# Layer 3 of a four-layer gated block: the router and the later batch steps issued one round later, with constant products in the last chain

## The chip, the cores and the metric

The kernel runs on one core of one Trainium2 chip. The metric is the device time of an execution in microseconds; the median of three runs is compared.

## What is computed

Four layers act on x, four batches of 256 tokens with 128 features. Each layer is an attention on a context and a feed-forward part, both added to x behind a gate. The change lies in layer 3 alone:

```python
x = x + tanh(g_xattn[3]) * L3_xattn(ctx, layernorm(x))   # latent attention: 8 heads of 64, keys of context and latents
x = x + tanh(g_ffn[3]) * L3_ffn(layernorm(x))

def L3_ffn(x):                                # E, D, R, K = 8, 128, 32, 2
    topv, topi = top_k(x @ gate_w, 2)
    w = softmax(topv)
    s = silu(einsum('bnd,edr->bner', x, Wu)) * einsum('bnd,edr->bner', x, Wv)
    Y = einsum('bner,erd->bned', s, Wo)
    return einsum('bnkd,bnk->bnd', take_along_axis(Y, topi[..., None], 2), w)
```

## The kernel before

The program is written engine by engine: TensorE (PE), VectorE (DVE), ScalarE (ACT), GpSimd (POOL) and SyncE (SP) each have one list of instructions, executed in order, and semaphores join them. Layer 3 runs in rounds. A batch has 16 units of attention (a head and half of the batch's 256 queries), so there are 64 units and ROUNDS3 = 32 rounds of two units each, and behind them TAIL3 = 12 more rounds in which only finishing steps are left.

In round r TensorE issues the score products of units 2r and 2r + 1 (line 1816), the turned probabilities of round r - 1 (line 1764) and the weighing of round r - 2 (line 1830). VectorE takes the minimum of each unit's scores (line 1224) and copies one turned unit of the round before (line 1230); ScalarE does the exponentials (line 796), copies the other turned unit (line 803) and, in even rounds, rounds the next chunk of keys and queries (line 786), whose rest GpSimd computes (line 728). A unit's scores wait for the exponential of the same bank's last unit.

Between these stand the finishing steps of each batch b. The function `_batch3(r, behind)` says which batch has its step "behind" in round r: the one with r = 9 + 8b + behind. So each step comes once in eight rounds, and batch 3's steps fall into rounds 33 and later. The steps, by the word the prediction uses for them:

- spread sums (behind 0, line 1845): TensorE spreads the reciprocals of the softmax sums over two banks, ScalarE copies them (line 746), VectorE scales the attention rows (line 1247);
- output product (behind 1, line 1858), then VectorE's update of x and its statistics (behind 2, lines 1252 to 1261) and GpSimd's root (line 711);
- normed rows (behind 3, line 1272), turned by TensorE (line 1866) and copied by ScalarE (behind 4, line 821);
- router (line 1874) and even uv product (behind 4) and odd uv product (behind 5), both line 1882; the two are the tiles 2b and 2b + 1 of the batch;
- VectorE's part of the router (behind 5, lines 1289 to 1302), ScalarE's tanh (behind 5 and 6, line 827) and the exponential of the router's difference (behind 6, line 833);
- gate: two VectorE instructions for each tile (lines 1311 and 1313, behind 6 and 7), and the coefficients, six small ones (lines 1320 to 1325, behind 6); GpSimd multiplies the rows of a tile by them (line 720, the s rows in `Sx`);
- the turn of s (behind 8, line 1889), ScalarE's copy of it (line 746), the y3 product (behind 9, line 1897) and VectorE's last update of x (behind 10, line 1266), after which SyncE stores the batch.

All small results of TensorE go through two PSUM banks in turn. The list MISC, written by `_plan_misc` (line 127), fixes their order, and `room(name)` makes TensorE wait until the result two places back has been read by its engine:

```python
i = AT[name]
if i >= 2:
    emptied(pe, MISC[i - 2][0])
return MB[i % 2]
```

`keep_busy(n, bank)` (line 1681) issues n products of a constant tile of ones with itself into a bank that nobody reads (line 1684). Each fp32 product shows as two records in the trace.

Of the kernel before, what the change touches and what calls it, by code (L numbers as in the profile page):

```python
# [34 lines left out]
ACT = mybir.ActivationFunctionType  # L35
# [51 lines left out]
ROUNDS3, TAIL3 = N3 // 2, 12  # L87
# [8 lines left out]
def _plan_misc():  # L96
# [32 lines left out]
    for r in range(ROUNDS3 + TAIL3):  # L129
        for behind, names in ((0, "rb.0 rb.1"), (1, "wo3"), (3, "ln9"), (4, "router3 uv.0"), (5, "uv.1"), (8, "sT"),  # L130
                              (9, "y3")):
            b = _batch3(r, behind)
            for name in names.split() if b is not None else ():
                name, _, t = name.partition(".")
                m.append((f"{name}.{2 * b + int(t)}" if t else f"{name}.{b}", "A" if name in ("rb", "ln9", "sT") else "V"))
# [8 lines left out]
def build(nc, I, out):  # L144
    with ExitStack() as ctx:
# [229 lines left out]
        def rows_of(b):  # L375

            return slice(S * b, S * b + S)
# [213 lines left out]
        def _(pool):  # L591
# [139 lines left out]
            for r in range(ROUNDS3 + TAIL3):  # L731
                if r % 2 == 0 and r // 2 + 1 < ROUNDS3 // 2:
                    rest_of_chunk(r // 2 + 1)
                if _batch3(r, 2) is not None:
                    root(_batch3(r, 2))
                for k in range(2):
                    if _batch3(r, 6 + k) is not None:
                        expert_rows(2 * _batch3(r, 6 + k) + k)
# [3 lines left out]
        def _(act):  # L742
# [62 lines left out]
            def finished_batch(r):  # L805
# [7 lines left out]
                b = _batch3(r, 8)  # L813
# [5 lines left out]
                if b is not None:  # L819
                    bank = filled(act, f"ln9.{b}")  # L820
                    nc.scalar.activation(xnT[:, rows_of(b)], bank[:, 0:S], ACT.Copy).then_inc(misc_emptied_a, 1)
                for k in range(2):
                    b = _batch3(r, 5 + k)
                    if b is not None:
                        act.wait_ge(out_read, GROUPS[3] + b + 1)
                        bank = filled(act, f"uv.{2 * b + k}")
                        nc.scalar.activation(spread[:, 0, rows_of(k)], bank[:, 0:S], ACT.Tanh, scale=0.5) \
                            .then_inc(silu3, 1)
                b = _batch3(r, 6)
                if b is not None:  # L830
                    act.wait_ge(router_in, 2 + b + 1)
                    c = slice(2 * b, 2 * b + 2)
                    nc.scalar.activation(rw[:, 1, c], rw[:, 0, c], ACT.Exp).then_inc(router_exp, 1)

# [237 lines left out]
        def _(dve):  # L1072
# [159 lines left out]
            def finished_batch(r):  # L1232

                b = _batch3(r, -1)
# [28 lines left out]
                b = _batch3(r, 10)  # L1263
# [10 lines left out]
                b = _batch3(r, 5)  # L1274
                if b is not None:
                    latent_router(b)
                b = _batch3(r, 6)
                if b is not None:
                    latent_gate(2 * b)
                    latent_coefficients(b)  # L1280
                b = _batch3(r, 7)
                if b is not None:
                    latent_gate(2 * b + 1)
# [389 lines left out]
        def _(pe):  # L1673
# [176 lines left out]
            def finished_batch(r):  # L1850

                b = _batch3(r, 1)
                if b is not None:
                    bank = room(f"wo3.{b}")
# [7 lines left out]
                if b is not None:  # L1862
                    bank = room(f"ln9.{b}")
# [4 lines left out]
                b = _batch3(r, 4)  # L1868
                if b is not None:
                    bank = room(f"router3.{b}")  # L1870
# [6 lines left out]
                for k in range(2):  # L1877
                    b = _batch3(r, 4 + k)
# [5 lines left out]
                b = _batch3(r, 8)  # L1884
                if b is not None:
                    bank = room(f"sT.{b}")
# [4 lines left out]
                b = _batch3(r, 9)  # L1891
                if b is not None:
                    bank = room(f"y3.{b}")
# [341 lines left out]
```

## Time and profile before

| what | value |
|---|---|
| median of 3 runs | 757.82 us (752.92 to 759.09) |
| profiled execution, its own time | 757.12 us |
| its span in the trace | 754.3 us |
| busy in the span | PE 689.9 us (91%), DVE 528.5 (70%), ACT 415.9 (55%), POOL 200.6 (27%) |

The 2.8 us between the profiled execution's own time and its span lie around the program. The busy shares are averages over all four layers. Times in the trace count from the span's start, and layer 3's rounds begin at 598.64 us.

### The profile page before, as it was taken

Reading aid. Unit: us, or ns where it says so; the run is one execution under the profiler, and the core shown is the slowest. Engines: PE = TensorE matmul, PEld = TensorE weight load, DVE = VectorE, ACT = ScalarE, POOL = GpSimd, SP = SyncE. Lnnn points to the kernel's source line nnn. Section 1 sums busy time; section 2 is a strip of 40 time slices with the busy share of each in tenths; the row PEclk is TensorE's granted clock in tenths of the full one; section 3 lists DMA queues with packets and bytes.
Section 4 is the critical chain, followed back from the end, with each engine's and each line's share of the span. In section 5 each row is a group of like instructions: output and inputs, shape, how many; then the busy total and the mean of one; then the engine's idle time right before and its main releaser. Section 6 shows DMA issues by size and latency. Waiting matters only on the chain.

```text
span 754.3 us, 13869 instructions
## 1 busy us (share of the span) xinstructions
PE 689.9 (91%) x4642; PEld 549.7 (73%) x4642; DVE 528.5 (70%) x1560; ACT 415.9 (55%) x905; POOL 200.6 (27%) x230
## 2 busy tenths in 40 slices
PE   7878999999999999989889999898999999999984
PEld 5567989887777787777779998676753467676763
DVE  7354778867899976478589998548857456666553
ACT  3455868367666664333135655387635476566640
POOL 3213222342344531110210000127723423222301
PEclk9597999989999999999999999989999999999997
DMA  4897998573422000000060001015222000000000
GB/s 133 262 303 221 278 308 276 166 196 110 164 89 87 3 0 29 1 1 1 1 195 2 1 2 62 31 34 179 83 60 53 0 2 1 1 10 1 9 2 14
DMA packets 45409, 63.60 MB, mean 84 GB/s; under 512 B 6146, under 2 KB 26714, under 8 KB 44186
## 3 DMA queue, kind: packets, MB, share of 16 engines
q1 hardware_dynamic: 45338, 62.72, 27.4%
q8 instruction: 37, 0.61, 0.4%
q14 instruction: 34, 0.28, 0.1%
HBM read 44.28 MB, written 16.32 MB: 80 GB/s over the span
## 4 chain that ended last, share of the span: by engine, by line
PE 56%; DVE 18%; DMA 8%; issue 7%; ACT 7%; SPq 2%; POOL 2%; DVEq 0%; POOLq 0%; ACTq 0%
PE ps L1783 7%; PE ps L1934 7%; PE ps L1935 6%; PE ps L1936 6%; DMA relpos<-arenaB 5%; PE ps L1764 5%; PE ps L1816 3%; PE ps L1684 3%; PE ps L1830 2%; DVE PT L1166 2%; DVE Sx L1154 2%; DVE hl L1442 2%; DMA arenaB<-relpos 1%; PE ps L1749 1%; DVE smin L1224 1%
## 5 line engine op out<-in xcount | busy, mean ns | idle before, releaser
L769 ACT ACTIVATE PR<-Sx,smin 128x256 f32<-128x256 f32 (+1 forms) x264 | 102.2, 447 | 59.0 <-DVE smin L1154 57.8
L1783 PE MATMUL ps<-v,PT 128*128 128x96 f32 x768 | 105.9, 284 | 6.0 <-DVE PT L1166 6.0
L1783 PEld LDWEIGHTS ps<-v,PT 128*128 128x128 f32 x768 | 99.1, 202 | 9.5 <-DVE PT L1166 9.1
L1764 PE MATMUL ps<-in_front,PR 128*128 128x128 f32 x656 | 99.1, 283 | 3.7 <-ACT PR L769 2.9
L1764 PEld LDWEIGHTS ps<-in_front,PR 128*128 128x128 f32 x656 | 75.8, 145 | 17.8 <-issue 11.3
L645 POOL TENSOR_TENSOR wl<-ring,wh 128x256 fp32r<-128x256 f32 x64 | 57.4, 902 | 78.9 <-ACT wh L881 78.9
L1684 PEld LDWEIGHTS ps<-ones 128*128 128x128 f32 x568 | 70.2, 201 | 3.4 <-issue 1.8
L1684 PE MATMUL ps<-ones 128*128 128x128 f32 x568 | 71.4, 284 | 1.0 <-POOL ones L593 1.0
L1224 DVE TENSOR_REDUCE smin<-ps 128x1 f32<-128x512 f32 x64 | 41.2, 685 | 43.2 <-PE ps L1816 43.1
L796 ACT ACTIVATE PR<-ps,smin 128x512 f32<-128x512 f32 x64 | 43.4, 683 | 48.9 <-DVE smin L1224 39.9
L1166 DVE COPY PT<-ps 128x512 f32<-128x512 f32 x100 | 68.7, 687 | 2.3 <-PE ps L1764 1.9
L1934 PE MATMUL ps<-xh,wh 128*128 128x512 f32 x160 | 65.3, 408 | 3.0 <-ACT PT L932 2.3
L1936 PE MATMUL ps<-xh,wl 128*128 128x512 f32 x160 | 64.7, 404 | 0.0
L1935 PE MATMUL ps<-xl,wh 128*128 128x512 f32 x160 | 64.6, 404 | 0.0
L918 ACT ACTIVATE hh<-PR 128x512 fp32r<-128x512 f32 x64 | 40.4, 632 | 42.8 <-PE ps L1936 34.4
L1154 DVE CUSTOM_DVE_ANT_0 Sx<-ps,arenaB 128x128 f32<-128x128 f32 (+1 forms) x128 | 39.2, 354 | 34.6 <-PE ps L1749 21.6
L614 POOL TENSOR_TENSOR rstd<-veps,mhalf 128x4 f32<-128x4 f32 x16 | 16.5, 1029 | 170.4 <-DVE veps L1092 170.4
L1442 DVE TENSOR_TENSOR hl<-PR,hh 128x512 fp32r<-128x512 f32 x64 | 53.9, 843 | 9.8 <-ACT hh L918 9.0
L1434 DVE SCALAR_TENSOR_TENSOR PR<-ps,in_hb,sg 128x512 f32<-128x512 f32 x64 | 47.9, 749 | 11.7 <-ACT sg L909 7.6
L637 POOL TENSOR_SCALAR_AFFINE_SELECT arenaB<-arenaB 128x256 f32<-128x256 f32 (+1 forms) x48 | 23.3, 487 | 79.0 <-DMA arenaB<-relpos 79.0
L909 ACT ACTIVATE sg<-ps,in_hb 128x512 f32<-128x512 f32 x64 | 43.3, 677 | 1.1 <-PE ps L1936 1.0
L662 POOL TENSOR_TENSOR xnT<-xnT,Sx 128x512 f32<-128x512 f32 x24 | 35.1, 1465 | 30.9 <-DVE Sx L1419 30.7
(316 smaller groups left out, 1397.6 us busy)
## 6 DMA issues: line engine op xcount, KB each, us to landing
relpos<-arenaB SPq DMA_DIRECT2D x48, 256.0 KB, 4.5
arenaB<-relpos SPq DMA_DIRECT2D x48, 256.0 KB, 4.5
arenaA<-cwd SPq DMA_DIRECT2D x16, 512.0 KB, 5.4
ring<-in_f_dram SPq DMA_DIRECT2D x24, 256.0 KB, 4.0
arenaA<-qpd SPq DMA_DIRECT2D x24, 192.0 KB
arenaA<-kpd SPq DMA_DIRECT2D x24, 192.0 KB
ring<-in_g_dram SPq DMA_DIRECT2D x16, 128.0 KB, 2.8
qpd<-ring SPq DMA_DIRECT2D x8, 192.0 KB, 2.9
```

The lines of the kernel that those rows point to most:

```text
L645: nc.gpsimd.tensor_tensor(wl[:, s, a:a + PIECE], ring[:, s, a:a + PIECE], wh[:, s, a:a + PIECE].bitcast(F32), ALU.subtract).then_inc(m["w_ ...
L769: ins = nc.scalar.activation(PR[:, u % 2, k * w:(k + 1) * w], Sx[:, u % 2, k * w:(k + 1) * w], ACT.Exp, bias=smin[:, u % 2, k:k + 1], scal ...
L1154: ins = nc.vector.tensor_tensor_reduce(Sx[:, u % 2, k * w:(k + 1) * w], SC[u % 2][:, k * w:(k + 1) * w], added, 1.0, 3e38, ALU.add, ALU.mi ...
L1166: nc.vector.tensor_copy(PT[:, u % 2, :], TP[u % 2]).then_inc(probsT_copied["V"], 1)
L1224: nc.vector.tensor_reduce(smin[:, u % 2, 0:1], SC[u % 2], AX.X, ALU.min).then_inc(min_ready, 1)
L1442: nc.vector.tensor_tensor(hl[:, k, :], PR[:, k, :], hh[:, k, :].bitcast(F32), ALU.subtract) \
L1684: nc.tensor.matmul(bank[:, 0:P], ones[:], ones[:], start=True, stop=True)
L1764: ins = nc.tensor.transpose(TP[u % 2][:, P * k:P * k + P], PR[:, u % 2, P * k:P * k + P], ident[:])
L1783: ins = nc.tensor.matmul(OB[grp % 2][:, 9 * hh:9 * hh + WIDE], pt, v9[:, a:a + WIDE], start=(jt == 0), stop=(jt == last))
L1934: nc.tensor.matmul(out, wh[:, w, at:at + P], xs_hi, start=start, stop=False)
L1935: nc.tensor.matmul(out, wh[:, w, at:at + P], xs_lo, start=False, stop=False)
L1936: return nc.tensor.matmul(out, wl[:, w, at:at + P], xs_hi, start=False, stop=stop)
```

## The change

The router's product and all later steps are issued one round later: router and even uv product behind 5, odd uv behind 6, VectorE's router behind 6, tanh behind 6 and 7, even gate and coefficients behind 7, odd gate behind 8 (now ahead of all other finishing steps of its round), s rows behind 7 and 8, the turn of s behind 9, y3 behind 10, the last update behind 11. TAIL3 grows to 13. ScalarE's exponential of the router now stands ahead of the tanh of its round; for the last batch it is issued a round earlier than for the others, and the coefficients stand ahead of the last batch's even gate. From round 33 on, TensorE issues constant products ahead of each finishing step: 6, 9, 3, 12 and 3.

```diff
-ROUNDS3, TAIL3 = N3 // 2, 12
+ROUNDS3, TAIL3 = N3 // 2, 13
...
-        for behind, names in ((0, "rb.0 rb.1"), (1, "wo3"), (3, "ln9"), (4, "router3 uv.0"), (5, "uv.1"), (8, "sT"),
-                              (9, "y3")):
+        for behind, names in ((0, "rb.0 rb.1"), (1, "wo3"), (3, "ln9"), (5, "router3 uv.0"), (6, "uv.1"), (9, "sT"),
+                              (10, "y3")):
...
-                    if _batch3(r, 6 + k) is not None:
-                        expert_rows(2 * _batch3(r, 6 + k) + k)
+                    if _batch3(r, 7 + k) is not None:
+                        expert_rows(2 * _batch3(r, 7 + k) + k)
...
-                b = _batch3(r, 8)
+                b = _batch3(r, 9)
                 if b is not None:
                     if b >= 1:
                         filled(act, f"y3.{b - 1}")
...
+                for behind in (6, 7):
+                    b = _batch3(r, behind)
+                    if b is not None and (b == NB - 1) == (behind == 6):
+                        act.wait_ge(router_in, 2 + b + 1)
+                        c = slice(2 * b, 2 * b + 2)
+                        nc.scalar.activation(rw[:, 1, c], rw[:, 0, c], ACT.Exp).then_inc(router_exp, 1)
                 for k in range(2):
-                    b = _batch3(r, 5 + k)
+                    b = _batch3(r, 6 + k)
...
             def finished_batch(r):
 
+                b = _batch3(r, 8)
+                if b is not None:
+                    latent_gate(2 * b + 1)
                 b = _batch3(r, -1)
...
-                b = _batch3(r, 5)
+                b = _batch3(r, 6)
                 if b is not None:
                     latent_router(b)
-                b = _batch3(r, 6)
-                if b is not None:
-                    latent_gate(2 * b)
-                    latent_coefficients(b)
                 b = _batch3(r, 7)
                 if b is not None:
-                    latent_gate(2 * b + 1)
+                    if b == NB - 1:
+                        latent_coefficients(b)
+                    latent_gate(2 * b)
+                    if b < NB - 1:
+                        latent_coefficients(b)
...
+                last = r >= ROUNDS3 + 1
                 b = _batch3(r, 1)
                 if b is not None:
+                    keep_busy(6 if last else 0, SC[0])
                     bank = room(f"wo3.{b}")
...
+                    keep_busy(9 if last else 0, SC[0])
                     bank = room(f"ln9.{b}")
...
-                b = _batch3(r, 4)
+                b = _batch3(r, 5)
                 if b is not None:
+                    keep_busy(3 if last else 0, SC[0])
                     bank = room(f"router3.{b}")
...
-                b = _batch3(r, 8)
+                b = _batch3(r, 9)
                 if b is not None:
+                    keep_busy(12 if last else 0, SC[0])
                     bank = room(f"sT.{b}")
...
-                b = _batch3(r, 9)
+                b = _batch3(r, 10)
                 if b is not None:
+                    keep_busy(3 if last else 0, SC[0])
                     bank = room(f"y3.{b}")
```

The first place is VectorE around rounds 23 to 25, where batch 1's gates and coefficients stand beside batch 2's minima. `rw`, `oh` and `cw` are the coefficients, `smin` the minima, `qkf` with `ps` a gate, `rinv` the reciprocal of batch 2's sums and `sg` its scaled rows. Before, from the coefficients on, which stand behind the even gate:

```order
L1320 TENSOR_SCALAR rw<-rw 128x2
L1321 RECIPROCAL rw<-rw 128x2
L1322 TENSOR_TENSOR rw<-rw 128x2
L1323 TENSOR_TENSOR oh<-oh,rw 128x16
L1324 TENSOR_TENSOR oh<-oh,rw 128x16
L1325 TENSOR_TENSOR cw<-oh 128x16
L1224 TENSOR_REDUCE smin<-ps 128x1 x2
L1230 COPY qkf<-ps 128x512
L1239 RECIPROCAL rinv<-sums 128x16
L1311 SCALAR_TENSOR_TENSOR qkf<-qkf,ps 128x256
L1313 TENSOR_TENSOR qkf<-ps,qkf 128x256
```

And in the changed kernel, where the reciprocal and the even gate stand just ahead of these rows:

```order
L1323 TENSOR_SCALAR rw<-rw 128x2
L1324 RECIPROCAL rw<-rw 128x2
L1325 TENSOR_TENSOR rw<-rw 128x2
L1326 TENSOR_TENSOR oh<-oh,rw 128x16
L1327 TENSOR_TENSOR oh<-oh,rw 128x16
L1328 TENSOR_TENSOR cw<-oh 128x16
L1224 TENSOR_REDUCE smin<-ps 128x1 x2
L1230 COPY PT<-ps 128x512
L1314 SCALAR_TENSOR_TENSOR qkf<-qkf,ps 128x256
L1316 TENSOR_TENSOR qkf<-ps,qkf 128x256
L1250 TENSOR_TENSOR sg<-ps,qkf 128x512 x2
```

The minima behind the coefficients were those of round 24 and are now those of round 25, and the odd gate now stands in round 25, directly ahead of the scaled rows.

The second place is TensorE from batch 3's spread sums (`rinv`) to the end. `sg` marks the output product, `xn` the turned rows, `in_wr` the router, `in_front,Sx` the turn of s, `arenaA,Sx` the y3 product, and `ones` the constant products. Before:

```order
L1845 MATMUL ps<-in_front,rinv 64x128 x16
L1830 MATMUL ps<-qkf,arenaB 64x128 x8
L1889 MATMUL ps<-in_front,Sx 128x128 x4
L1858 MATMUL ps<-arenaA,sg 128x128 x8
L1897 MATMUL ps<-arenaA,Sx 128x128 x4
L1866 MATMUL ps<-in_front,xn 128x128 x2
L1874 MATMUL ps<-in_wr,xnT 128x8 x2
L1882 MATMUL ps<-arenaA,xnT 128x512 x2
```

In the changed kernel, from the six constant products ahead of the output product on:

```order
L1687 MATMUL ps<-ones 128x128 x6
L1863 MATMUL ps<-arenaA,sg 128x128 x8
L1687 MATMUL ps<-ones 128x128 x12
L1897 MATMUL ps<-in_front,Sx 128x128 x4
L1687 MATMUL ps<-ones 128x128 x3
L1906 MATMUL ps<-arenaA,Sx 128x128 x4
L1687 MATMUL ps<-ones 128x128 x9
L1872 MATMUL ps<-in_front,xn 128x128 x2
L1687 MATMUL ps<-ones 128x128 x3
L1881 MATMUL ps<-in_wr,xnT 128x8 x2
L1889 MATMUL ps<-arenaA,xnT 128x512 x2
L1687 MATMUL ps<-ones 128x128 x12
```

Batch 2's turn of s went from ahead of batch 3's output product to behind it, and 24 of the constant products stand between that product and batch 3's turned rows; the condition r >= 33 holds for batch 2's last two steps as well.

## Rows read from the trace of the kernel before

**Rows 1.** TensorE's timeline, rounds 19 to 27: start, us, line, operation, records, idle before.

```profile
671.88 0.50 PE L1816 MATMUL ps<-kh,qh 64*128 64x512 f32 x2
...
674.82 0.78 PE L1816 MATMUL ps<-kh,qh 64*128 64x512 f32 x2
...
679.10 0.51 PE L1816 MATMUL ps<-kh,qh 64*128 64x512 f32 x2
...
683.18 0.58 PE L1874 MATMUL ps<-in_wr,xnT 128*128 128x8 f32 x4 [1.06 <-ACT xnT L821]
...
684.65 0.50 PE L1816 MATMUL ps<-kh,qh 64*128 64x512 f32 x2
...
688.73 0.50 PE L1816 MATMUL ps<-kh,qh 64*128 64x512 f32 x2
...
691.67 0.77 PE L1816 MATMUL ps<-kh,qh 64*128 64x512 f32 x2
...
695.41 1.07 PE L1816 MATMUL ps<-kh,qh 64*128 64x512 f32 x2 [0.46 <-ACT PR L796]
...
697.90 1.97 PE L1845 MATMUL ps<-in_front,rinv 128*64 128x128 f32 x32
...
700.67 0.66 PE L1889 MATMUL ps<-in_front,Sx 128*128 128x128 f32 x4
...
701.26 0.50 PE L1816 MATMUL ps<-kh,qh 64*128 64x512 f32 x2
...
706.09 1.06 PE L1897 MATMUL ps<-arenaA,Sx 128*128 128x128 f32 x8
...
707.07 0.50 PE L1816 MATMUL ps<-kh,qh 64*128 64x512 f32 x2
```

**Rows 2.** VectorE's timeline in rounds 23 and 24.

```profile
689.72 1.29 DVE L1224 TENSOR_REDUCE smin<-ps 128x1 f32<-128x512 f32 x2 [0.85 <-PE ps L1816]
...
690.93 0.68 DVE L1230 COPY PT<-ps 128x512 f32<-128x512 f32 x1
...
691.52 0.41 DVE L1311 SCALAR_TENSOR_TENSOR qkf<-qkf,ps 128x256 f32<-128x256 f32 x1
...
692.78 0.17 DVE L1320 TENSOR_SCALAR rw<-rw 128x2 f32<-128x2 f32 x1 [0.38 <-ACT rw L833]
...
693.77 1.28 DVE L1224 TENSOR_REDUCE smin<-ps 128x1 f32<-128x512 f32 x2
```

**Rows 3.** Timeline from the last copy to the last product.

```profile
728.96 0.68 DVE L1230 COPY qkf<-ps 128x512 f32<-128x512 f32 x1
...
730.12 0.42 DVE L1313 TENSOR_TENSOR qkf<-ps,qkf 128x256 f32<-128x256 f32 x1
...
734.21 2.02 PE L1858 MATMUL ps<-arenaA,sg 128*128 128x128 f32 x16 [0.92 <-DVE sg L1247]
...
739.00 0.49 PE L1866 MATMUL ps<-in_front,xn 128*128 128x128 f32 x2 [1.88 <-DVE xn L1272]
...
740.68 0.18 DVE L1289 COPY lg<-ps 128x16 f32<-128x16 f32 x1 [1.57 <-PE ps L1874]
...
741.85 0.26 DVE L1302 TENSOR_TENSOR oh<-in_iota,lixf 128x16 f32<-128x16 f32 x2
...
746.82 0.62 POOL L720 TENSOR_TENSOR Sx<-qkf,cw 128x256 f32<-128x256 f32 x1 [0.29 <-DVE qkf L1313]
...
747.58 1.08 PE L1889 MATMUL ps<-in_front,Sx 128*128 128x128 f32 x4 [3.42 <-POOL Sx L720]
...
749.51 2.05 PE L1897 MATMUL ps<-arenaA,Sx 128*128 128x128 f32 x8 [0.84 <-ACT Sx L746]
```

**Rows 4.** Windows: us, busy of PE, PEld, DVE, ACT, POOL; granted clock; DMA; GB/s.

```profile
734.21:739.00 4.79, 2.92 (x24) 2.75 (x25) 2.23 (x9) 0.00 (x0) 0.70 (x1) 1.00 0.00 0
...
740.50:744.30 3.80, 3.66 (x6) 1.07 (x5) 2.14 (x13) 0.43 (x2) 0.00 (x0) 0.55 0.00 0
```

**Rows 5.** TensorE's timeline in layer 2's end, fourteen constant products in a row.

```profile
544.43 3.29 PE L1684 MATMUL ps<-ones 128*128 128x128 f32 x28
```

More of the change, by code:

```diff
@@ L828, in finished_batch @@
                             .then_inc(silu3, 1)
-                b = _batch3(r, 6)
-                if b is not None:
-                    act.wait_ge(router_in, 2 + b + 1)
-                    c = slice(2 * b, 2 * b + 2)
-                    nc.scalar.activation(rw[:, 1, c], rw[:, 0, c], ACT.Exp).then_inc(router_exp, 1)
             def latent_attention():
@@ L1262, in finished_batch @@
                         .then_inc(variance_ready, 1)
-                b = _batch3(r, 10)
+                b = _batch3(r, 11)
                 if b is not None:
@@ L1273, in finished_batch @@
                                                 ALU.subtract, ALU.mult).then_inc(rows_normed, 1)
-                b = _batch3(r, 5)
+                b = _batch3(r, 6)
                 if b is not None:
                     latent_router(b)
-                b = _batch3(r, 6)
-                if b is not None:
-                    latent_gate(2 * b)
-                    latent_coefficients(b)
                 b = _batch3(r, 7)
                 if b is not None:
-                    latent_gate(2 * b + 1)
+                    if b == NB - 1:
[3 more added lines that the diff above has]
+                        latent_coefficients(b)
             def latent_router(b):
@@ L1877, in finished_batch @@
                 for k in range(2):
-                    b = _batch3(r, 4 + k)
+                    b = _batch3(r, 5 + k)
                     if b is not None:
```

## The prediction

> **What bounds the kernel now.** The diff touches only layer 3, the last 155 us, so I read that stretch alone: first the order of TensorE's work, then what VectorE does beside it, then the tail behind the last round, then the granted clock.
>
> TensorE paces the rounds. Round 19 starts its score products at 671.88, round 20 at 674.82, rounds 21 to 27 at 679.10, 684.65, 688.73, 691.67, 695.41, 701.26 and 707.07 [rows 1]. A round with nothing of a finished batch in it takes 2.94 us (19 to 20, 23 to 24). Eight rounds, with one batch's whole finish among them, take 707.07 - 671.88 = 35.19 us. Two places hold stalls. In round 21 the router's products start at 683.18 after 1.06 us of waiting for ScalarE's copy of the turned rows, which stands behind the same round's exponentials. In rounds 24 and 25 TensorE waits for ScalarE's exponentials (0.46 us in front of 695.41, and slow scores behind it). VectorE shows why: in round 23 it does the minima (689.72), a copy (690.93), a gate (691.52), waits 0.38 us, does the coefficients (692.78), and the next round's minima start only at 693.77 [rows 2], 2.1 us after that round's scores began instead of 0.99 us (688.73 to 689.72).
>
> Behind the last round there is one chain. Batch 3's output product starts at 734.21, its turned rows at 739.00, its router's logits are read at 740.68, the s rows are turned at 747.58, and the last product starts at 749.51 [rows 3]. The clock was full (1.00) from 734.21 to 739, with TensorE busy 2.92 of 4.79 us, and 0.55 from 740.5 to 744.3 [rows 4]; the last turn and product took 1.08 and 2.05 us, where the same product took 1.06 us at 706.09 [rows 1, 3]. So the tail's products run at 1.2 GHz and cost double.
>
> **The change part by part.** No arithmetic goes; the s rows, gates, router and so on are only issued elsewhere, and 48 constant products come in. SP's queue keeps its order. The pieces' prices, from [rows 1]: router with the even uv product 684.65 - 683.18 = 1.47 us; the odd uv product 4.08 - 2.94 = 1.14; turning s 701.26 - 700.67 = 0.59; the y3 product 707.07 - 706.09 = 0.98; the output product 5.81 - 2.94 - 0.98 = 1.89; half of the spread sums 0.90.
>
> *Term A, the eight rounds of a batch.* Round by round, before and after:
> Round 19: 2.94 to about 4.3. It gets y3 (0.98), and y3's bank is now the one two places back, the output product's, which VectorE empties behind minima and copy: 0.99 + 1.21 + 0.59 + about 0.45 for the update (the gate's half took 0.42 [rows 3]) = 3.3 us into the round, so 0.4 us of waiting. Round 20: 4.28 to 4.2; the wait for the normed rows stays. Round 21: 5.55 to 3.0, router gone and its stall with it; a round later the copy is long done. Round 22: 4.08 to 2.94 + 1.47 = 4.41. Round 23: 2.94 to 4.08. Round 24: 3.74 to 2.94, as the coefficients now delay the minima of round 25, not of 24.
> Round 25: 5.85 to 6.6. Here is the new wait. The second half of the spread sums needs the bank of the odd uv product, and that is emptied by the odd gate, which the change puts into this very round, behind its minima and copy. VectorE in round 24: 0.99 to the minima, 1.21, 0.59, 0.2 for a reciprocal, a gate at 692.78 - 0.38 - 691.52 = 0.88, coefficients 0.99: the minima of round 25 start 4.9 us after round 24 began, so 1.95 into round 25; 1.21 + 0.59 + 0.88 more end the odd gate at 4.65. The second half could start at about 3.0 (2.49 to the spread sums at 697.90, a little less without the slow scores, plus 0.90). Stall about 1.65; then 0.90 and the weighing at 0.97, so 6.6. Queued behind the stalled product on TensorE are the weighing and all of round 26; VectorE waits for that weighing. Bounds of this wait: 0 if the gate comes in time, 2.5 if its tanh or the coefficients' exponential is late too. I take 1.65, for it adds up from rows. Round 26: 5.81 to 2.94 + 1.89 + 0.59 = 5.42.
> The sum is 4.3 + 4.2 + 3.0 + 4.4 + 4.1 + 2.95 + 6.6 + 5.4 = 34.95, against 35.19: -0.2, twice (rounds 13 to 20 and 21 to 28): **-0.4 us**.
>
> *Term B, rounds 29 and 30*, the last batch but one: as rounds 21 and 22, -2.55 + 0.33 = **-2.2 us**. What was pushed out lands behind the rounds.
>
> *Term C, from round 31 to batch 3's output product.* Before, VectorE did the last copy (728.96), a reciprocal and the odd gate (ends 730.54), and the output product followed that gate by 3.67 us [rows 3]. Now the even gate (0.88) and the coefficients (0.99) stand between copy and odd gate, and the second half of the spread sums waits for it. **+1.9 us** (bounds +0.5, if part of it hides under the odd uv product now in round 31, and +2.5). The six constant products in front fit into the wait for VectorE's scaled rows.
>
> *Term D, from there to the turned rows.* Before 739.00 - 734.21 = 4.79. Now TensorE has, in order: the output product 1.89; twelve constant products; the turn of batch 2's s; its y3 product; nine more; then batch 3's rows. Fourteen constant products took 3.29 us [rows 5], 0.235 each at most, so 2.8 and 2.1; the turn to the y3 product is 747.58 to 749.51 = 1.93 less 0.49 for the full clock, 1.45 (three products lie under ScalarE's copy in it); y3 0.98. Sum 9.2. VectorE's statistics and GpSimd's root hid in the 4.79 before and hide easily in 9.2. **+4.45 us**. The twelve and nine were meant for waits, but in front of batch 2's s and behind y3 there is no wait as long.
>
> *Term E, from the turned rows to the end.* Before, 8.58 us to the turn of s. Now the logits are read at 740.68 - 739.00 = 1.68 and the router's part ends 742.11 - 740.68 = 1.43 later; the exponential no longer queues behind two tanh, so the coefficients (0.99) follow at once, then two gates (1.76), 0.2 to GpSimd's rows and 747.58 - 746.82 = 0.76 behind their start: 6.8. That is -1.8. The uv products at full clock are done before they are asked for. The turn to y3 gives 0.45, y3 itself 2.05 - 1.06 = 1.0. **-3.25 us**, -1.1 if the clock falls as before.
>
> Sum: -0.4 - 2.2 + 1.9 + 4.45 - 3.25 = +0.5. The profiled execution took 757.12 us (span 754.3 and 2.8 around it); that gives 757.6. The median shown, 757.82, is 0.7 above that execution, so on its scale it would be 758.3; I keep 757.7.
>
> One rule bears on E. In [rows 4] the granted clock fell after a stretch in which TensorE was busy 61%. The Trainium skill, page "TensorE: Matmul & The Clock Gate", section "What's actually happening", says that throttled is the default state and activity releases it. With constant products in every gap the rule gives E its full -3.25; no row here shows this tail filled up.
>
> **The rivals.**
> *No bank wait (faster).* If the odd gate ends before the second half of the spread sums wants its bank, round 25 is 5.0 and A gains 1.65 twice more: 757.7 - 3.3 = 754.4. For it: VectorE's idle 0.38 us in [rows 2] goes as the exponential moves up. Against it: minima and copy stand ahead of the gate in its queue.
> *The clock falls anyway (slower).* Somewhere between 734 and 740 the clock drops as it did before, since the second half of the spread sums now leaves TensorE idle for 1.65 us. If it falls behind the turned rows, E is -1.1: 759.8. If it falls ahead of the 24 products, they cost 5.5 us more (their 5.6 doubles, as y3 does), the turn and y3 1.5 more: 759.8 + 7 = 766.8. It decides from the point where [rows 4]'s second line would stand ahead of 739.
> *The products hide (faster).* If the last batch's normed rows come later than the nine products, D shrinks; by the statistics chain that fits in 4.79 it can't by more than 1 us: 756.7. I count it into the forecast.
>
> **How the numbers follow.** Forecast 0.62, no bank wait 0.2, clock falling late 0.13, early 0.05. A measurement of this kernel tells about 1% (7.6 us) from no change; only the early fall reaches that, and the runs shown spread over 6 us themselves. Faster by over 1%: 0.04 (two rivals' gains with a low run); slower: 0.07; within: 0.89. The range takes in 754.4 and 759.8 with a microsecond or so of spread: 753.3 to 761.2; the forecast's own is 756 to 759.5.
>
> **What would show it.** Right: no router stall behind rounds 13, 21 and 29; TensorE idle for 1 to 2 us in the middle of the spread sums of rounds 17, 25 and 33, released by VectorE's gate; 9 us between batch 3's output product and its turned rows, filled with constant products; 6.8 us from there to the turn of s; granted clock near 1.00 to the end. Wrong: spread sums without a gap, a tail shorter by over 2 us, or a clock near 0.5 in it.

## The result, and the profile after

| kernel | median | range, runs | ratio to before, 95% interval | layer 3 in the profiled execution |
|---|---|---|---|---|
| before | 756.37 us | 752.92 to 759.09, 11 | | 155.66 us |
| changed | 761.65 us | 755.53 to 765.58, 11 | 1.0073 [1.0051, 1.0096] | 161.35 us |

The change makes the kernel slower, by 0.73%, some 5.3 us. The forecast was 757.7 us, practically no change, with a range up to 761.2; the median lies above it. "Layer 3" is the time from the first score product of round 0 to the end of the span; it grew by 5.69 us in the profiled executions, about what the medians lost. The changed kernel's profiled execution (765.58 us, span 763.8) is its slowest of the eleven: its layers ahead of layer 3, which the change doesn't touch, took 602.45 us instead of 598.64. So all comparisons below are made inside layer 3.

Where the 5.69 us stand, by the five terms of the prediction (stages read from TensorE's timelines of the two kernels):

| term | stage | before | after | difference | predicted |
|---|---|---|---|---|---|
| A | rounds 13 to 28 | 70.39 | 75.18 | +4.79 | -0.4 |
| B | rounds 29 and 30 | 9.62 | 7.68 | -1.94 | -2.2 |
| C | round 31 to batch 3's output product | 10.30 | 12.38 | +2.08 | +1.9 |
| D | output product to turned rows | 4.79 | 8.96 | +4.17 | +4.45 |
| E | turned rows to the end | 15.30 | 11.89 | -3.41 | -3.25 |

Four terms are right to 0.3 us. The miss, 5.19 us, is in term A, and 4.8 us of it are in two rounds, 17 and 25. TensorE's timeline of the changed kernel answers to [rows 1]; the columns are start, us, engine and line, operation, records, and in brackets the idle time ahead with its releaser:

```profile
691.47 0.61 PE L1881 MATMUL ps<-in_wr,xnT 128*128 128x8 f32 x4
...
700.00 0.78 PE L1819 MATMUL ps<-kh,qh 64*128 64x512 f32 x2
...
702.20 1.09 PE L1848 MATMUL ps<-in_front,rinv 128*64 128x128 f32 x16
705.62 1.97 PE L1848 MATMUL ps<-in_front,rinv 128*64 128x128 f32 x16 [2.33 <-DVE qkf L1316]
707.37 1.68 PE L1833 MATMUL ps<-qkf,arenaB 128*64 128x128 f32 x16
708.98 0.51 PE L1819 MATMUL ps<-kh,qh 64*128 64x512 f32 x2
...
714.35 0.50 PE L1819 MATMUL ps<-kh,qh 64*128 64x512 f32 x2
...
717.69 1.16 PE L1906 MATMUL ps<-arenaA,Sx 128*128 128x128 f32 x8 [0.32 <-DVE x L1255]
718.78 0.50 PE L1819 MATMUL ps<-kh,qh 64*128 64x512 f32 x2
```

The router's wait is gone (691.47, no bracket; 1.06 us before). Round 25 begins at 700.00 and round 26 at 708.98: 8.98 us, where 6.6 were predicted and 5.85 stood before. In its middle is the predicted gap, released by the odd gate (line 1316), but it is 2.33 us long instead of 1.65. And behind the gap the second half of the spread sums has a row of 1.97 us where the first half has one of 1.09; from its start to the weighing are 707.37 - 705.62 = 1.75 us, and the weighing takes 708.98 - 707.37 = 1.61 where it takes 1.0 elsewhere. Round 17 is the same to 0.02 us (9.00, gap 2.34).

VectorE's timeline answers to [rows 2]:

```profile
698.05 1.29 DVE L1224 TENSOR_REDUCE smin<-ps 128x1 f32<-128x512 f32 x2 [0.85 <-PE ps L1819]
699.26 0.68 DVE L1230 COPY qkf<-ps 128x512 f32<-128x512 f32 x1
...
700.84 0.17 DVE L1323 TENSOR_SCALAR rw<-rw 128x2 f32<-128x2 f32 x1
...
701.73 1.25 DVE L1328 TENSOR_TENSOR cw<-oh 128x16 f32<-128x16 f32 x1
702.90 1.28 DVE L1224 TENSOR_REDUCE smin<-ps 128x1 f32<-128x512 f32 x2
...
704.70 0.40 DVE L1314 SCALAR_TENSOR_TENSOR qkf<-qkf,ps 128x256 f32<-128x256 f32 x1
705.14 0.42 DVE L1316 TENSOR_TENSOR qkf<-ps,qkf 128x256 f32<-128x256 f32 x1
```

The row to look at is 701.73: the last of the six coefficient instructions, on 128 by 16 numbers, takes 1.25 us. Grouped by form, this line has "x4 | 0.7, 175" in the kernel before (busy us, mean ns) and here

```profile
L1328 DVE TENSOR_TENSOR cw<-oh 128x16 f32<-128x16 f32 x4 | 2.9, 713 | 0.1
```

that is, two of the four, in the rounds 16 and 24, are seven times as long. GpSimd's timeline says what stood beside it:

```profile
701.68 1.27 POOL L728 TENSOR_TENSOR kl<-arenaA,kh 128x512 fp32r<-128x512 f32 x1 [7.00 <-ACT kh L786]
```

Before, GpSimd had nothing to do beside the coefficients: it stood idle for 2.78 us until the last of them gave it its next work.

```profile
693.93 0.62 POOL L720 TENSOR_TENSOR Sx<-qkf,cw 128x256 f32<-128x256 f32 x1 [2.78 <-DVE cw L1325]
```

Now GpSimd began the rest of the next heads' keys at 701.68, 0.05 us ahead, and ended at 702.95; VectorE's small instruction ended at 702.98. The coefficients took 702.90 - 700.84 = 2.06 us instead of the 0.99 of before, and everything behind them on VectorE (minima, copy, odd gate) came that much later. The reason lies in the rounds' numbers: a step behind 6 falls into an odd round (15, 23), one behind 7 into an even round (16, 24), and GpSimd computes the rest of a chunk in even rounds, up to 28. So batches 2 and 3, whose coefficients stand behind that, don't meet it.

The tail answers to [rows 3]: first TensorE, then two rows of VectorE on the chain.

```profile
742.95 2.02 PE L1863 MATMUL ps<-arenaA,sg 128*128 128x128 f32 x16
744.81 2.84 PE L1687 MATMUL ps<-ones 128*128 128x128 f32 x24
747.49 0.60 PE L1897 MATMUL ps<-in_front,Sx 128*128 128x128 f32 x4
...
749.90 2.17 PE L1687 MATMUL ps<-ones 128*128 128x128 f32 x18
751.91 0.38 PE L1872 MATMUL ps<-in_front,xn 128*128 128x128 f32 x2
...
755.09 2.84 PE L1687 MATMUL ps<-ones 128*128 128x128 f32 x24
758.42 0.63 PE L1897 MATMUL ps<-in_front,Sx 128*128 128x128 f32 x4 [0.49 <-POOL Sx L720]
...
759.89 1.13 PE L1906 MATMUL ps<-arenaA,Sx 128*128 128x128 f32 x8 [0.17 <-ACT Sx L746]
```

```profile
753.47 0.17 DVE L1292 COPY lg<-ps 128x16 f32<-128x16 f32 x1 [2.38 <-PE ps L1881]
...
757.07 0.42 DVE L1316 TENSOR_TENSOR qkf<-ps,qkf 128x256 f32<-128x256 f32 x1
```

Twelve and nine constant products (24 and 18 records) stand between output product and turned rows and cost 2.68 and 2.01 us; the last product takes 1.13 us instead of 2.05. The windows (us, busy time and instructions of PE, PEld, DVE, ACT, POOL; granted clock; DMA share and GB/s) answer to [rows 4]:

```profile
705.62:707.55 1.93, 1.93 (x18) 1.93 (x20) 0.00 (x0) 0.60 (x1) 0.61 (x1) 0.50 0.00 0
...
742.95:752.00 9.05, 8.88 (x78) 8.72 (x78) 2.36 (x9) 0.60 (x1) 0.70 (x1) 1.00 0.06 16
751.91:763.80 11.89, 8.45 (x60) 6.92 (x58) 4.16 (x22) 1.95 (x5) 1.23 (x2) 0.98 0.05 13
```

So the tail keeps its full clock (1.00 and 0.98), as forecast. The clock was low somewhere else: at 0.50, which is 1.2 GHz, directly behind the 2.33 us gap in round 25.

### The profile page after: what moved, and what is told of

Read it like the earlier page. It is cut to its first block, busy times and chain, and to the rows that moved or that the text cites. A ratio compares the mean times of both kernels' runs of the same rounds, so it can differ in the third digit from the quotient of the medians.

```text
span 763.8 us, 14061 instructions
## 1 busy us (share of the span) xinstructions
PE 698.2 (91%) x4738; PEld 560.2 (73%) x4738; DVE 530.5 (69%) x1560; ACT 416.0 (54%) x905; POOL 200.3 (26%) x230
## 4 chain that ended last, share of the span: by engine, by line
PE 57%; DVE 19%; DMA 7%; issue 7%; ACT 5%; SPq 2%; POOL 2%; DVEq 0%; POOLq 0%; ACTq 0%
PE ps L1786 7%; PE ps L1943 6%; PE ps L1945 6%; PE ps L1944 6%; PE ps L1767 5%; DMA relpos<-arenaB 4%; PE ps L1687 4%; PE ps L1819 4%; PE ps L1833 3%; DVE PT L1166 2%; DMA arenaB<-relpos 2%; DVE Sx L1154 2%; DVE hl L1445 1%; PE ps L1752 1%; DVE smin L1224 1%
## 5 line engine op out<-in xcount | busy, mean ns | idle before, releaser
L1687 PEld LDWEIGHTS ps<-ones 128*128 128x128 f32 x664 | 82.9, 202 | 4.0 <-issue 2.4
L1687 PE MATMUL ps<-ones 128*128 128x128 f32 x664 | 84.6, 285 | 1.0 <-POOL ones L593 1.0
L1154 DVE CUSTOM_DVE_ANT_0 Sx<-ps,in_maskf 128x128 f32<-128x128 f32 (+1 forms) x128 | 39.2, 354 | 6.9 <-PE ps L1752 4.6
```

The source lines that it names most:

```text
L1154: ins = nc.vector.tensor_tensor_reduce(Sx[:, u % 2, k * w:(k + 1) * w], SC[u % 2][:, k * w:(k + 1) * w], added, 1.0, 3e38, ALU.add, ALU.mi ...
L1687: nc.tensor.matmul(bank[:, 0:P], ones[:], ones[:], start=True, stop=True)
```

## The experiments

The theory after these readings: rounds 17 and 25 are long because the second half of the spread sums waits for the bank that the odd gate empties, that gate being late by the coefficient instruction beside GpSimd, and because the clock halves behind that gap. The rivals: the rounds are long for another reason; the constant products, or the later steps, carry the gain or the loss at the end.

All ratios are to the kernel before, run on the same chip in the same comparison (medians of before: 756.60, 31 runs, for the first four kernels; 757.48, 31 runs, for the next four; 757.84, 13 runs, for the last). Where an interval holds 1, the times alone show no difference from the kernel before; what is read then is layer 3 of one profiled execution of each kernel.

**The odd gate a round earlier.** Behind the coefficients in the round of the even gate:

```diff
-                b = _batch3(r, 8)
-                if b is not None:
-                    latent_gate(2 * b + 1)
                 b = _batch3(r, -1)
...
                     if b < NB - 1:
                         latent_coefficients(b)
+                    latent_gate(2 * b + 1)
```

> The odd gate goes back one round, behind the coefficients; all else as in the changed kernel. If the bank of the odd uv product is what holds the second half of the spread sums in rounds 17 and 25, TensorE's 2.34 us of idle there falls below 0.9 us, the second half takes about 0.9 us instead of 1.8, round 17 lasts 6.0 to 6.4 us instead of 9.00, and layer 3 (first score product to the end of the span, 161.35 in the changed kernel, 155.66 before) comes to 155 to 156.5. Rival, the wait comes from elsewhere (the scaled rows, ScalarE's copies) and the loss sits in the tail's constant products: round 17 stays near 9 us and layer 3 within 1 us of 161.35.

755.85 us, ratio 1.0015 [0.9986, 1.0043]; layer 3 156.11 us. Rounds 17 and 25 are 5.71 and 5.72 us, shorter than expected, the rounds behind them 6.03. The row of the second half in round 17:

```profile
661.16 1.09 PE L1846 MATMUL ps<-in_front,rinv 128*64 128x128 f32 x16 [0.54 <-DVE qkf L1314]
```

The gap shrinks from 2.34 to 0.54 us, still released by the odd gate, and the half takes 1.09 us again. One small step of VectorE's order was worth 5.24 us of layer 3. The bank wait is the place; what made it so long is still open here. The last coefficient instruction of round 16 is as slow as in the changed kernel, and the loss is gone all the same, because TensorE no longer waits for as much behind it:

```profile
659.07 1.25 DVE L1326 TENSOR_TENSOR cw<-oh 128x16 f32<-128x16 f32 x1
```

**Constant products in the gap.** Ten between the two halves of the spread sums of batches 1 and 2, in columns of the attention bank that nobody reads then:

```diff
                 for s in range(2):
+                    if s == 1 and b in (1, 2):
+                        keep_busy(10, OB[1][:, 384:512])
                     bank = room(f"rb.{2 * b + s}")
```

> Ten constant products between the two halves of the spread sums of rounds 17 and 25, into a part of a bank that the weighing behind them starts anew. If the second half and the weighing run at half clock because TensorE stood idle in front of them, they take 0.9 and 1.0 us again instead of 1.76 and 1.62, the granted clock stays at 1.00, round 17 falls from 9.00 to about 7.5, and layer 3 from 161.35 to about 158.4. Rival, the slow half has another cause (a bank, a port): round 17 stays at 9.0 us or more.

759.47 us, ratio 1.0041 [1.0011, 1.0072]; layer 3 158.39 us, rounds 17 and 25 7.55 and 7.54.

```profile
663.50 2.50 PE L1687 MATMUL ps<-ones 128*128 128x128 f32 x20
665.93 1.09 PE L1850 MATMUL ps<-in_front,rinv 128*64 128x128 f32 x16
666.85 1.04 PE L1833 MATMUL ps<-qkf,arenaB 128*64 128x128 f32 x16
```

The wait is as long as it was, only filled. The half and the weighing behind it run at full speed: 9.00 - 7.55 = 1.45 us a round is what the halved clock cost, and the gap itself is the rest.

**The coefficients ahead of the even gate**, with the exponential a round earlier, for all batches:

```diff
-                for behind in (6, 7):
+                for behind in (6,):
                     b = _batch3(r, behind)
-                    if b is not None and (b == NB - 1) == (behind == 6):
+                    if b is not None:
...
-                    if b == NB - 1:
-                        latent_coefficients(b)
+                    latent_coefficients(b)
                     latent_gate(2 * b)
-                    if b < NB - 1:
-                        latent_coefficients(b)
```

> For all batches the router's exponential is issued a round earlier and the coefficients stand ahead of the even gate, as the change has it for the last batch alone. If the 1.25 us of the last coefficient instruction in round 16 (0.17 us before) comes from running beside GpSimd's rest of the chunk, the instruction takes 0.17 us again, since the coefficients are then over before GpSimd starts, the minima of round 17 start 1.1 us earlier, TensorE's idle in the spread sums falls from 2.34 to about 1.25, and layer 3 to 157 to 159 (157 if the clock then stays full). Rival, the instruction is slow for another reason: it stays near 1.25 us and layer 3 near 161.35. A third: the gate meets GpSimd instead and takes the 1.1 us over.

755.87 us, ratio 0.9988 [0.9960, 1.0015]; layer 3 155.88 us (157 to 159 was expected), rounds 17 and 25 6.35 and 6.38. VectorE and TensorE around round 17:

```profile
661.72 0.17 DVE L1325 TENSOR_TENSOR cw<-oh 128x16 f32<-128x16 f32 x1
662.61 1.28 DVE L1224 TENSOR_REDUCE smin<-ps 128x1 f32<-128x512 f32 x2
```

```profile
665.32 1.09 PE L1845 MATMUL ps<-in_front,rinv 128*64 128x128 f32 x16 [1.15 <-DVE qkf L1313]
```

VectorE has the same instructions in the round, only in another order, and the last coefficient takes 0.17 us. It no longer meets GpSimd's product, which starts at 662.46 and now lies beside the end of the even gate and the minima. The gap is 1.15 us and the clock stays full (1.00 from 665.32 to 667.20).

**Constant products for the last batch only**, ahead of the turn of s and the y3 product:

```diff
-                    keep_busy(12 if last else 0, SC[0])
+                    keep_busy(12 if last and b == NB - 1 else 0, SC[0])
                     bank = room(f"sT.{b}")
...
-                    keep_busy(3 if last else 0, SC[0])
+                    keep_busy(3 if last and b == NB - 1 else 0, SC[0])
                     bank = room(f"y3.{b}")
```

> The twelve and three constant products in front of batch 2's turn of s and y3 are left out; batch 3's stay. By the prediction's term D the way from the output product to the turned rows falls from 8.96 to about 6.3 us, the rest of the tail stays, and layer 3 comes to 158.5 to 159; rounds 17 and 25 stay at 9.0 us and the kernel stays slower than before by about 3 us. If the tail's constant products were the whole loss, the kernel would be back at the time of before or under it; if they hide, layer 3 stays at 161.35.

759.59 us, ratio 1.0048 [1.0013, 1.0083]; layer 3 158.79 us. The output product to the turned rows is 6.27 us instead of 8.96, with no other stage of the tail changed. So 2.7 us of term D are the twelve products that batch 2's steps got, which no wait covered. Rounds 17 and 25 have the same gap (2.34) but are 8.47 and 8.59, not 9.0, and the rounds behind them 5.99 and 5.88 instead of 5.36 and 5.37: the half clock came a little later, behind most of the second half, and reached into the next round.

```profile
666.16 1.21 PE L1848 MATMUL ps<-in_front,rinv 128*64 128x128 f32 x16 [2.34 <-DVE qkf L1316]
667.15 1.93 PE L1833 MATMUL ps<-qkf,arenaB 128*64 128x128 f32 x16
```

The two rounds together are as long as in the changed kernel (14.46 against 14.36), and the edit touches nothing there.

**Both gates in one round**, the coefficients first (the edit of the third run, and the odd gate directly behind the even one):

```diff
-                b = _batch3(r, 8)
-                if b is not None:
-                    latent_gate(2 * b + 1)
...
+                    latent_coefficients(b)
                     latent_gate(2 * b)
+                    latent_gate(2 * b + 1)
```

> The changed kernel, but in layer 3 each batch's exponential runs a round earlier, its coefficients go ahead of the even gate, and both gates of a batch run in one and the same round, behind the coefficients. Theory (the rest in rounds 17 and 25 comes from the gate's bank being free only after the coefficients, and the half clock follows the rest): no idle time of TensorE in the spread sums, rounds 17 and 25 about 5.0 us each, 18 and 26 about 5.4, the granted clock 1.00 there, layer 3 about 153.4 us against 161.35 of the changed kernel and 155.66 of before. Rival (the rounds are long for a reason that has nothing to do with the order of the gates): rounds 17 and 25 stay at 8 us or more and layer 3 at about 161.

755.14 us, ratio 0.9981 [0.9950, 1.0011]; layer 3 153.53 us. TensorE's spread sums in round 17:

```profile
659.70 1.97 PE L1843 MATMUL ps<-in_front,rinv 128*64 128x128 f32 x32
```

All 32 records in one piece, at 1.00; rounds 17 and 25 are 4.97, the next ones 5.61 and 5.64. With this, rounds 13 to 28 take 67.6 us: 2.8 less than before. The later router does pay in the rounds, once the odd gate isn't pushed into the round that wants its bank. Ahead of batch 3's spread sums TensorE is idle for 1.76 us here, and their row shows the full clock:

```profile
725.95 1.97 PE L1843 MATMUL ps<-in_front,rinv 128*64 128x128 f32 x32 [1.76 <-DVE qkf L1311]
```

**All mended**: the two edits before it together, and five constant products instead of nine ahead of the last turned rows.

```diff
-                    keep_busy(9 if last else 0, SC[0])
+                    keep_busy(5 if last else 0, SC[0])
                     bank = room(f"ln9.{b}")
```

> As the run with both gates in one round, and further: the constant products ahead of the turn of s and the y3 product only for the last batch, and five constant products instead of nine ahead of the last batch's turned rows. Theory (the output product to the turned rows grew by the products that stand there, not by the later round): that stage about 5.4 us against 8.96 of the changed kernel and 4.79 of before, the turned rows to the turn of s still about 6.5 and the y3 product to the end about 3.9, layer 3 between 149.9 and 150.8 us, so some 5 to 6 us less than the kernel before. Rival (nine products were needed to hold the clock): with five the clock falls in the tail, the turned rows to the turn of s go back to about 7.5 and the y3 product to the end to 4.8, layer 3 about 152.5.

750.64 us, ratio 0.9926 [0.9897, 0.9955]; layer 3 150.07 us. This one beats the kernel before, and with it the changed one. TensorE at the turned rows, and the window from there to the end:

```profile
735.68 1.28 PE L1682 MATMUL ps<-ones 128*128 128x128 f32 x10
736.80 0.46 PE L1867 MATMUL ps<-in_front,xn 128*128 128x128 f32 x2
```

```profile
736.80:748.80 12.00, 8.53 (x60) 6.95 (x58) 4.24 (x23) 1.95 (x5) 1.23 (x2) 1.00 0.08 24
```

The stage is 5.38 us, the five products fill the wait for the normed rows, and the clock holds to the end; the rival (nine were needed) is out.

**The kernel before with constant products**, nothing moved: 9, 3, 12 and 3 ahead of the last batch's four steps.

```diff
-                    keep_busy(9 if last else 0, SC[0])
+                    keep_busy(9 if b == NB - 1 else 0, SC[0])
                     bank = room(f"ln9.{b}")
```

(and so for the router, the turn of s and y3, in the rounds of before)

> The kernel before, nothing moved, with the constant products of the change for the last batch alone: nine ahead of the turned rows, three ahead of the router, twelve ahead of the turn of s, three ahead of the y3 product. Theory (the products alone carry the gain at the end, and the moves alone the loss in the rounds): rounds as before, output product to turned rows about 4.8 us, turned rows to turn of s 6.7 instead of 8.58, turn of s to y3 product 1.47 instead of 1.93, y3 product to the end 3.9 instead of 4.79, layer 3 about 152.4 us against 155.66, about 3 us faster than the kernel before. Rival (the later steps shortened the end): the last two stages stay near 1.93 and 4.79, layer 3 stays at 155 or above.

752.50 us, ratio 0.9958 [0.9929, 0.9988]; layer 3 152.58 us. The rounds are those of before. In the tail the turned rows to the turn of s take 6.88 us, the turn to the y3 product 1.46, y3 to the end 3.86, and the output product to the turned rows 4.79, just as before:

```profile
736.06 2.17 PE L1684 MATMUL ps<-ones 128*128 128x128 f32 x18
738.10 0.49 PE L1867 MATMUL ps<-in_front,xn 128*128 128x128 f32 x2
```

Here nine products cost nothing: they fill the wait that had been 1.88 us [rows 3]. The products without a single move are worth 3.1 us. Of the 3.41 us that term E brought, the later steps and the new order of exponential and coefficients carried the last 0.3 or so.

**The changed kernel without constant products:**

```diff
-                    keep_busy(12 if last else 0, SC[0])
                     bank = room(f"sT.{b}")
```

(and so at the four other places)

> The changed kernel without any constant products. Theory: rounds 17 and 25 stay at 9.0 us, output product to turned rows falls from 8.96 to about 5.3, the end goes at half clock as before (turned rows to turn of s about 7.5, turn of s to y3 product 1.93, y3 product to end 4.79), layer 3 about 160 us. Rival (the products have no part in the clock of the end): the turned rows to the turn of s stay at 6.5 and the y3 product to the end at 3.9, layer 3 about 157.5.

761.89 us, ratio 1.0059 [1.0030, 1.0088]; layer 3 159.68 us. Two windows of the tail, from the turned rows on:

```profile
746.10:753.10 7.00, 4.01 (x11) 1.58 (x11) 3.91 (x22) 1.35 (x4) 1.23 (x2) 0.66 0.07 20
753.10:759.80 6.70, 3.12 (x12) 2.46 (x12) 0.48 (x1) 0.60 (x1) 0.00 (x0) 0.50 0.07 20
```

The clock falls in the first window and is at half to the end, with 1.93 and 4.78 us for the last two stages, as before. The output product to the turned rows falls to 5.35, so nearly all of term D was constant products. Rounds 17 and 25 are 8.55 and 8.67 instead of the expected 9.0; each together with the round behind it takes 14.46, as in the run with the products for the last batch only; so their length has nothing to do with the products. A second number missed: the turned rows to the turn of s take 6.95 us, between the theory's 7.5 and the rival's 6.5. Where the clock falls, the later steps in their new order are worth 8.58 - 6.95 = 1.63 us here; at full clock they are worth 6.88 - 6.51 = 0.37. Either the products or the new order takes most of the same wait, and together they don't add up.

**GpSimd's order.** The changed kernel with one edit on GpSimd's list, so that its split product doesn't run while VectorE does the coefficients:

```diff
+                if _batch3(r, 7) is not None:
+                    expert_rows(2 * _batch3(r, 7))
                 if r % 2 == 0 and r // 2 + 1 < ROUNDS3 // 2:
                     rest_of_chunk(r // 2 + 1)
...
-                for k in range(2):
-                    if _batch3(r, 7 + k) is not None:
-                        expert_rows(2 * _batch3(r, 7 + k) + k)
+                if _batch3(r, 8) is not None:
+                    expert_rows(2 * _batch3(r, 8) + 1)
```

> The changed kernel, but on GpSimd a batch's even s rows go ahead of the next heads' split products in the round of the even gate, so no GpSimd product runs while VectorE adds up the coefficients. Theory (the last coefficient instruction stood still for 1.08 us because GpSimd's product ran beside it, and that made the difference between the 1.65 us of waiting I predicted and the 2.34 seen, and the fall of the clock): that instruction 0.17 us instead of 1.25, TensorE's idle time in the spread sums of rounds 17 and 25 about 1.2 us, the granted clock 1.00 behind it, rounds 17 and 25 about 6.4 us instead of 9.0, layer 3 about 156.2 us against 161.35. Rival (the instruction is slow by what it reads or by its place behind the others): it stays at 1.25 us, the idle time at 2.34 and the rounds at 9.0.

756.03 us, ratio 0.9987 [0.9954, 1.0020]; layer 3 156.16 us, rounds 17 and 25 6.44 and 6.45. VectorE, GpSimd and TensorE in and behind round 16:

```profile
661.01 0.17 DVE L1329 TENSOR_TENSOR cw<-oh 128x16 f32<-128x16 f32 x1
661.11 1.28 DVE L1225 TENSOR_REDUCE smin<-ps 128x1 f32<-128x512 f32 x2
```

```profile
661.27 0.62 POOL L720 TENSOR_TENSOR Sx<-qkf,cw 128x256 f32<-128x256 f32 x1 [7.29 <-DVE cw L1329]
661.84 1.27 POOL L728 TENSOR_TENSOR kl<-arenaA,kh 128x512 fp32r<-128x512 f32 x1
```

```profile
663.83 1.09 PE L1849 MATMUL ps<-in_front,rinv 128*64 128x128 f32 x16 [1.25 <-DVE qkf L1317]
664.75 1.04 PE L1834 MATMUL ps<-qkf,arenaB 128*64 128x128 f32 x16
```

VectorE's, ScalarE's and TensorE's lists are those of the changed kernel word for word. The instruction is back at 0.17 us, the gap is 1.25 us, the clock behind it full, and layer 3 falls by 5.19 us. So 5.19 of the 5.69 us that the change cost go when GpSimd's product no longer stands beside two VectorE instructions of 128 by 16 numbers. The first run took off 5.24 with the product still beside them: the loss needs both, the slow instruction and an odd gate behind it that TensorE waits for.

## Why the prediction was wrong

**Term A, the failed step.** It is the line on round 25: "coefficients 0.99: the minima of round 25 start 4.9 us after round 24 began, so 1.95 into round 25; 1.21 + 0.59 + 0.88 more end the odd gate at 4.65 ... Stall about 1.65 ... so 6.6". The mechanism was right: the gap is where it was put, and the odd gate's bank releases it. The size was not. The coefficients' 0.99 us was read from [rows 2], at a time when GpSimd waited for them, and carried to a place where GpSimd's split product runs; there they took 2.06 us, as the last of the six stood still. The minima started 2.90 us into round 25, the odd gate ended at 5.56, and TensorE, idle from 3.29, waited 2.33 us instead of 1.65. The prediction lists every instruction of VectorE in that round and none of GpSimd.

The second part is the price behind the gap, 0.90 + 0.97 in the prediction. At half clock the two took 3.36 us, 1.49 more. From 6.6 to 8.98: 0.29 from the gap's later start, 0.68 from its length, 1.49 from the clock; the sum, 2.46, is 0.08 more than the difference, since the prediction's own terms (3.0, 1.65, 0.90, 0.97) add up to 6.52 and stand as 6.6. The rival "the clock falls anyway" had a stall of 1.65 us as its cause, and asked for its effect only in the tail behind 734 us. It struck directly behind the gap, twice, in rounds 17 and 25. The stated bounds of the wait, 0 to 2.5 us, held the 2.33, but by luck: the upper end was there for a late tanh or exponential, and neither was late. It wasn't carried to a halved clock either.

With GpSimd out of the way the same chain of sums holds: rounds of 6.44 us where 6.6 stood, a gap of 1.25 where 1.65 stood, and layer 3 0.50 us longer than before, where the terms add up to +0.5. Rounds 13 to 28 take 70.04 us there, 0.35 less than before, where -0.4 stood.

**The other rounds of A.** Round 19 was forecast at 4.3 and is 4.42, with a wait of 0.32 us ahead of y3 for the output product's bank (0.4 predicted); round 27, in the rows above, is its like at 4.43. Round 20: 4.2, is 4.10. Round 21: 3.0, is 2.95. Round 22: 4.41, is 4.73; the scores at its start are spread out (the row at 688.24 shows 0.78 us where most show 0.50). Round 26: 5.42, is 5.37.

**B, C, D, E** came out at -1.94, +2.08, +4.17 and -3.41. In C the six constant products did fit into the wait: without them the stage is 12.39 us. D and E were right for the reasons given: D is what the constant products cost where no wait covers them (without them the stage is 5.35 us, with the last batch's alone 6.27), and E is mostly the clock. That E's gain came from the later steps in part ("the exponential no longer queues behind two tanh") holds for the most part only where the clock falls: the products alone give 3.1 of the 3.41 us. For a fallen clock the prediction put E at -1.1 without showing the working; in the run without constant products it was 15.30 - 13.66 = 1.64 us shorter than before.

The rule on the clock weighed for E in the prediction, from the Trainium skill, page "TensorE: Matmul & The Clock Gate", section "What's actually happening", agrees with both ends of this case: with constant products ahead of every step the tail stayed at 1.00 and 0.98, without them it went to 0.50. The rule that was not weighed is in the Trainium skill, page "SBUF — State Buffer", section "Who interferes with whom": a VectorE instruction with two inputs in SBUF contends with a GpSimd instruction that reads SBUF, and the one that comes second stands still until the first has ended. The traces agree: 1.25 us beside GpSimd's product, ending 0.03 us behind it, and 0.17 us when it is moved.

**The rivals.** "No bank wait" is what both gates in one round makes of the change: there rounds 17 and 25 are 4.97 (5.0 predicted) and the rounds gain 2.8 us against before. "The products hide" is out: they cost 2.68 and 2.01 us.

## What to carry to other kernels

When a small step is moved on one engine, look at what the neighbours run at its new time, and not only at what it waits for: an instruction of 0.17 us grew to 1.25 here because a GpSimd product ran beside it, and layer 3 paid 2.6 us each time, because TensorE waited for a gate behind it; with that gate a round earlier the same instruction took 1.25 us and the loss was gone. Price a gap in TensorE's work with the half clock that may follow it; behind 2.33 us that was 1.5 us more, and constant products are a cure only where they lie in a wait, as five ahead of the turned rows did, while twelve ahead of a step that was ready cost 2.7 us. Take a mixed change apart: the moves and the products here hide each other's worth, and the best version (0.9926 of before) keeps both with three small corrections.

## What the runs showed of the hardware that was not expected

A VectorE instruction of 128 by 16 numbers whose two inputs lie in SBUF stood still for as long as a GpSimd product of 128 by 512 ran (1.25 against 0.17 us). VectorE instructions with an input in PSUM did not: beside the same product, in the run with both gates in one round, the gates kept their 0.42 us,

```profile
659.24 0.41 DVE L1309 SCALAR_TENSOR_TENSOR qkf<-qkf,ps 128x256 f32<-128x256 f32 x1
659.68 0.42 DVE L1311 TENSOR_TENSOR qkf<-ps,qkf 128x256 f32<-128x256 f32 x1
```

with GpSimd's product next to them from 659.09 to 660.36:

```profile
659.09 1.27 POOL L728 TENSOR_TENSOR kl<-arenaA,kh 128x512 fp32r<-128x512 f32 x1 [6.90 <-ACT kh L786]
```

TensorE's clock was halved directly behind a gap of 2.33 us, in the middle of rounds in which it is otherwise busy, and stayed full behind gaps of 1.25, 1.15 and 0.54 us at the same place, and behind the one of 1.76 us ahead of batch 3's spread sums. In two other kernels with practically the same gap (2.34 and 2.32 us) it fell about a microsecond later. What sets the moment of the fall no run here shows.
